# Attention loop: output units 2 and 5 evicted by ScalarE into two spare buffers and added by GpSimd, probabilities scaled by a one-tensor operation

### Which function is being tuned?

```python
def _dequant_matmul(x, qw, scales):                 # one scale per group of 128 rows
    w = (qw.astype(jnp.float32) - ZERO) * jnp.repeat(scales, GS, axis=0)
    return x @ w
...
q = rope(_dequant_matmul(h, qw_q, scales_q)); k = rope(_dequant_matmul(h, qw_k, scales_k))
v = _dequant_matmul(h, qw_v, scales_v)
scores = where(causal, q @ k.T / sqrt(128), min)
attn = softmax(scores)
ctx = attn @ v
x = x + _dequant_matmul(ctx, qw_o, scales_o)
```

### What was edited?

`SPARED` lists the output units that go by ScalarE and GpSimd. It grows from unit 5 to units 2 and 5, each with a buffer of its own. ScalarE waits with an eviction until the addition of the same buffer's content before it is done. The scaling of the probabilities changes from a multiplication of two tensors, one of them the reciprocals broadcast along the row, to a `tensor_scalar` with one reciprocal per partition.

```diff
-SPARED = (5,)
+SPARED = (2, 5)
...
-        spare = sb("spare", [P, TOK])
+        spares = [sb(f"spare{i}", [P, TOK]) for i in range(len(SPARED))]
+        spare = spares[0]
...
                             k = j * len(SPARED) + SPARED.index(n)
-                            due(act, spare_added, spare_c.at(g, k))
-                            scaled_copy(spare, i % 2, sc_o[:, (g * REP + j) * KT + n:(g * REP + j) * KT + n + 1],
+                            due(act, spare_added, spare_c.at(g, k - len(SPARED) + 1))
+                            scaled_copy(spares[SPARED.index(n)], i % 2, sc_o[:, (g * REP + j) * KT + n:(g * REP + j) * KT + n + 1],
                                         unit_c.at(g, at[j, "O", n][0] + 1))
...
             def add_spare(g, j, n, at):
                 due(pool, evac_s, evac_s_c.at(g, at[j, "O", n][2] + 1))
                 due(pool, spare_added, spare_c.at(g, j * len(SPARED) + SPARED.index(n) - (len(SPARED) - 1)))
-                pool.tensor_tensor(acc[:, n, :], acc[:, n, :], spare[:], ALU.add).then_inc(spare_added, 1)
+                pool.tensor_tensor(acc[:, n, :], acc[:, n, :], spares[SPARED.index(n)][:], ALU.add).then_inc(spare_added, 1)
...
-                        pool.tensor_tensor(prob[:, k % PROBS, 0:w], prob[:, k % PROBS, 0:w],
-                                           inv_total[:, n:n + 1].to_broadcast([P, w]),
-                                           ALU.mult).then_inc(norm_done, 1)
+                        pool.tensor_scalar(prob[:, k % PROBS, 0:w], prob[:, k % PROBS, 0:w], inv_total[:, n:n + 1],
+                                           None, ALU.mult).then_inc(norm_done, 1)
```

### What did one profiled run look like?

One profiled execution on the slowest core, in us unless ns is written; L12 is line 12 of the kernel. 1 busy time (PEld: TensorE's weight loads), 2 busy tenths in 40 slices (PEclk: granted clock), 3 DMA queues, 4 the chain that ended last, 5 costly groups with the idle time before them and its releaser, 6 DMA issues. The chain is left out here.

```text
span 1790.7 us, 21054 instructions
## 1 busy us (share of the span) xinstructions
PE 1586.8 (89%) x6880; PEld 1046.3 (58%) x6880; DVE 1356.7 (76%) x2078; ACT 914.7 (51%) x1686; POOL 578.1 (32%) x463
## 2 busy tenths in 40 slices
PE   4899999999999999999999988767899767888999
PEld 3466666666666666666666655465455446445444
DVE  7688788788788788788788867586578578678881
ACT  3345455455455455455554453233458776567630
POOL 2246346446446446446446444210110100000000
PEclk9999999999999999999999999979889855898999
DMA  5001101101102102101101000050634200000121
GB/s 183 24 25 59 36 25 59 36 24 59 36 24 59 36 24 59 36 25 59 36 24 48 24 25 23 18 190 37 129 74 69 91 1 1 1 36 1 47 77 41
DMA packets 30963, 84.20 MB, mean 47 GB/s; under 512 B 6006, under 2 KB 7304, under 8 KB 30600
## 3 DMA queue, kind: packets, MB, share of 16 engines
q1 hardware_dynamic: 30856, 82.87, 15.8%
HBM read 70.27 MB, written 12.58 MB: 46 GB/s over the span
## 5 line engine op out<-in xcount | busy, mean ns | idle before, releaser
L518 DVE SCALAR_TENSOR_TENSOR acc<-pj,sc_o,acc 128x1024 f32<-128x1024 f32 x232 | 293.8, 1278 | 89.4 <-PE pj L649 86.1
L628 POOL TENSOR_TENSOR prob<-prob,inv_total 128x512 f32<-128x512 f32 (+3 forms) x256 | 189.6, 745 | 385.4 <-DVE inv_total L560 385.4
L518 DVE SCALAR_TENSOR_TENSOR q_acc<-pj,sc_q,q_acc 128x1024 f32<-128x1024 f32 x224 | 286.2, 1278 | 34.5 <-PE pj L649 29.3
L649 PE MATMUL pj<-ctx_hi,w_o 128*128 128x512 f32 x528 | 237.1, 449 | 25.5 <-ACT spare L407 12.3
L649 PE MATMUL pj<-zT_hi,w_q 128*128 128x512 f32 x512 | 225.6, 441 | 4.0 <-PEq L81 3.1
L649 PE MATMUL pj<-ctx_lo,w_o 128*128 128x512 f32 x528 | 207.9, 394 | 0.0
L461 ACT ACTIVATE prob<-ps,low_max 128x512 f32<-128x512 f32 (+3 forms) x256 | 134.1, 526 | 144.4 <-DVE low_max L553 144.3
L649 PE MATMUL pj<-zT_lo,w_q 128*128 128x512 f32 x512 | 204.5, 399 | 0.0
L703 PE MATMUL ps<-kT,qT 128*128 128x512 f32 (+3 forms) x512 | 185.7, 445 | 10.5 <-ACT prob L461 10.5
L727 PE MATMUL pv<-probT,v 128*128 128x512 f32 (+3 forms) x512 | 169.5, 433 | 0.0
L649 PEld LDWEIGHTS pj<-ctx_hi,w_o 128*128 128x128 f32 x528 | 99.1, 188 | 110.5 <-DVE acc L518 43.0
(11 more groups left out here) (338 smaller groups left out, 3141.0 us busy)
## 6 DMA issues: line engine op xcount, KB each, us to landing
raw_o<-in_w_o SPq DMA_DIRECT2D x33, 512.0 KB, 3.6
raw_q<-in_w_q SPq DMA_DIRECT2D x32, 512.0 KB, 3.6
x_ring<-qk_kept SPq DMA_DIRECT2D x64, 128.0 KB, 5.1
ln_x<-in_x SPq DMA_DIRECT2D x8, 512.0 KB, 6.9
raw_kv<-in_w_k SPq DMA_DIRECT2D x8, 512.0 KB, 3.6
raw_kv<-in_w_v SPq DMA_DIRECT2D x8, 512.0 KB, 4.6
x<-in_x SPq DMA_DIRECT2D x8, 512.0 KB, 6.6
x_kept<-x SPq DMA_DIRECT2D x8, 512.0 KB, 2.9
```

Of the source, the lines that this page charges most:

```text
L518: dve.scalar_tensor_tensor(out=dst, in0=pj[slot][:], scalar=scale, in1=dst, op0=ALU.mult, op1=ALU.add).then_inc(evac_v, 1)
L628: pool.tensor_tensor(prob[:, k % PROBS, 0:w], prob[:, k % PROBS, 0:w], inv_total[:, n:n + 1].to_broadcast([P, w]), ALU.mult).then_inc(norm ...
L649: ins = pe.matmul(pj[slot][:, b * S:(b + 1) * S], lhs, part[:, b * S:(b + 1) * S], start=n == 0, stop=n == 1)
```

### What were the times without the change?

| | before |
|---|---|
| time, median of 3 runs | 1796.05 us (1792.18 to 1804.22) |
| span of the profiled execution | 1790.7 us |
| PE busy (share of the span) | 1586.8 us (89%) |
| DVE busy | 1356.7 us (76%) |
| ACT busy | 914.7 us (51%) |
| POOL busy | 578.1 us (32%) |
| DVE evictions of output units, L518 | x232, 1278 ns each |
| ACT eviction of output unit 5, L407 | x32, 1115 ns each |
| POOL addition of output unit 5, L618 | x32, 2395 ns each |
| POOL scaling of the probabilities, L628 | x256, 745 ns each in the mean of four widths |

### Did it help?

Slower: a run takes 1.7% more time than it did.

The changed kernel took 1828.74 us (median of 4 runs, 1827.20 to 1830.87) where the kernel before took 1795.57 us in the same session: a ratio of 1.0172, with a 95% interval of 1.0148 to 1.0195. It is 33 us slower.

What follows compares the result with a forecast made beforehand. The prediction took TensorE to set the pace in the attention loop. It summed 6 us from the shorter scaling chain and 1 us to 7 us, 1796 to 1789 us, with a range of 1772 to 1803 us.

Steps and rivals of the forecast that it cites:

- the new form saves 0.2 us at 256 columns and 0.4 us at 512: GpSimd's scaling of the probabilities: estimated saving per tile of the one-tensor form, against 613 and 1041 ns before.
- gain of 6 us: Chain from row sum to transpose: of TensorE's 7.4 us direct and 9.5 us copy waits, about 6 us should go.
- The rival that was named: GpSimd's one-tensor scaling 0.5 us a tile slower, half of 256 transposes waiting, about 1860 us; slower by over 1%: 0.11.
- Unit 2's eviction: Moving it takes 1.28 us off VectorE in each of 32 slots; earlier release finds no gap, gain 0 to 3 us.
- 0.4 us in one slot of four: GpSimd's extra addition for unit 2 pushes the next scaling by some 0.4 us in one slot of four.
- the chance of a slowdown over 1%: Whole kernel: 0.11 for slower by over 1%, beside 0.74 for within 1% and 0.15 for faster by over 1%.

### Why was the prediction wrong?

**The main cause.** The kernel is 33 us slower because GpSimd's one-tensor multiplication is slower than the two-tensor one with a broadcast operand, not faster: 1565 ns instead of 1041 ns for 512 columns. It stands on the path from the row sum to the transpose of the probabilities, where TensorE waits for it: the idle time of TensorE that its end released went from 7.4 to 38.0 us. With the one-tensor scaling alone, and unit 2 left with VectorE, the kernel took 1822.2 us against 1797.6 us, a ratio of 1.0149 (1.0124 to 1.0174) of the whole change's 1.0172. With it on the 512-column tiles alone it took 1826.9 us, a ratio of 1.0168.

**The step that failed: "the new form saves 0.2 us at 256 columns and 0.4 us at 512".** The prediction set the cost of the new scaling by a copy of 256 columns that took 399 ns on the same engine. A copy and a multiplication by a scalar both read one tensor, but the trace before held no `tensor_scalar` on GpSimd, and the likeness was assumed. Measured, the new form costs 0.31 us more at 256 columns and 0.52 us more at 512. The prediction's gain of 6 us was in fact a loss: with the new scaling alone the loop ended 22.6 us later. In the Trainium skill, page "GPSIMD Engine Reference", section "Engine selection", one-input work is put at roughly line rate; an estimate by it would have gone the same wrong way.

**The rival that was named** (a slower one-tensor form, 0.5 us a tile, 1860 us) had the mechanism and the slowdown per tile right, and its count of waiting tiles wrong. It took half of the 256 tiles; the runs show a quarter, the 64 tiles of 512 columns. Each of the two sequences of a slot (one query head) begins with the widest tile, and TensorE comes for it four places (of 20) after its scores. On these 64 tiles the scaling grew by 64 x 0.52 = 33.5 us. Before, TensorE stood idle for it 12 times, 7.4 us in all; after, 63 times and 38.0 us, which is 30.6 us more. The waits for the copies behind the transposes gave 4.4 us back, as they fell from 9.5 to 5.1 us. That leaves 26.2 us, beside the 26.8 us by which the loop ended later.

In the slot read closely, the 1041 ns of scaling ended 0.20 us ahead of the first sequence's transposes and 0.06 us ahead of the second's, and 0.06 us is also what passes when TensorE does wait. So the slack was 0.14 us and none, and 2 x 0.52 - 0.14 = 0.9 us is what TensorE's new idle times of 0.24 and 0.64 us add up to, though one by one 0.38 and 0.52 us would be expected. With the new form on the tiles of 128 to 384 columns alone the loop ended 0.9 us earlier than before, though GpSimd was busy for 60 us more. The slack of each tile, read in the timeline before, would have given the count of tiles that wait.

**Unit 2's eviction: right in the main.** The prediction gave 0 to 3 us for it, because unit 4, which it holds up, started right behind the product with the values and not behind VectorE. With unit 2 moved and the scaling put back, a group of four slots took 133.84 us, as before, and TensorE's wait for VectorE's output evictions stayed at 2.7 us, there and in the changed kernel. VectorE's 1.28 us a slot turned into waiting: its idle time before output evictions that ended with TensorE's work went from 86 to 127 us. The prediction also gave 0.4 us in one slot of four for GpSimd's extra addition; the trace of the changed kernel shows 0.5 us in such a slot, and only with the slower scaling. With unit 2 moved alone, the transposes waited no longer than before (7.5 us against 7.4 us).

**The range.** It ended at 1803 us and the chance of a slowdown over 1% was put at 0.11. Both rested on the speed of the new form, for which there was no row, so the rival deserved more than that.

**What stays open.** Of the 33 us, the profiles put 26.8 us inside the loop. The rest falls behind it, in code that none of the kernels changes. From the last output matmul to the end the profile shows 634.8 us before, 645.4 us after, 642.6 us with unit 2 moved alone, 641.1 us with the scaling alone, 641.7 us with it on the narrow tiles and 648.0 us with it on the wide ones. TensorE's granted clock there, a mean over stretches at its two levels of 1.2 and 2.4 GHz, was 0.86 of full speed before, 0.85 after and 0.84 in the longest; inside the loop it was 1.00 in all. The profile before is of the fastest run of its session. These differences are of the size of the spread between runs of the kernel before, 1792 to 1804 us, and the loops' ends do not order them. So the 0.2% (interval 0.02% to 0.40%) by which the kernel with unit 2 moved alone lies above the one before isn't seen in its loop, and whether it comes from the change was not settled.

### What carries over to other kernels?

An operation that replaces another on an engine whose result something waits for is costed by a row of that very operation; where the trace has none, a chance of its own belongs to the case that it is slower. Fewer operands need not make it shorter: on GpSimd, a multiplication with a broadcast operand was here the faster way to scale rows. What longer work costs is found by the slack of each instance, the end of the work against the start of what waits for it: here 64 of 256 instances carried all of it. And a mean over instances of one shape can mix two durations, so a cost per column is taken from shapes whose instances agree. Last, work taken off an engine gives nothing where the unit that it releases was started by something else.

### What did the runs show of the hardware?

On GpSimd, in fp32 over 128 partitions, a multiplication with a broadcast operand took 613 ns for 256 columns and 1041 ns for 512 (1.67 ns a column). One by a scalar from memory took 926 and 1565 ns, and one by a constant 851 and 1492 ns (both 2.50 ns a column). An addition of two full tensors took 1267 ns for 512 columns (in another part of the program) and 2395 ns for 1024 (2.20 ns a column). So at 512 columns the two-tensor form with a broadcast operand was the fastest of the three, and the one-tensor form was slower than the addition of two full tensors. Why, these runs do not show.

A scaling of 128 columns that took 0.40 us took 1.30 us in the seven places where VectorE ran a 1.20 us operation on two tensors in SBUF at the same time. Beside VectorE's evictions, which read one operand from PSUM, the scalings took no longer: 1.04 us for 512 columns with an eviction running from 0.17 us after its start. The coincidence holds in all seven, and no run took the operation away to test it.

In the Trainium skill, page "GPSIMD Engine Reference", section "Elementwise — side-by-side cycle accounting", a two-input loop is put at about 2.6 cycles an element at 1.2 GHz, which is 2.2 ns as an estimate from that page. The addition of two full tensors agrees with it at 2.20 ns a column, and the broadcast form, at 1.67 ns, runs faster than that.
